# A streamed graph product followed by a routed feed-forward layer: start, last block and order of the output turns are rearranged

### What does this kernel compute?

```python
def _layernorm(x, axis=-1, eps=1e-05):
    m = jnp.mean(x, axis=axis, keepdims=True)
    v = jnp.var(x, axis=axis, keepdims=True)
    return (x - m) / jnp.sqrt(v + eps)
...
    def _L0_gnn_ref(user_feat, item_feat, adj, W_item, b_item, W_user, b_user):
        h = item_feat @ W_item.T + b_item
        b = user_feat @ W_user.T + b_user
        return jax.nn.relu(adj @ h + b)
...
    def _L0_ffn_ref(h, gate_w, gate_b, w1, b1, w2, b2):
        ...
        logits = x @ gate_w + gate_b
        probs = jax.nn.softmax(logits, axis=-1)
        idx = jnp.argmax(probs, axis=-1)
        ...
        buf = jnp.zeros((E, C, D), dtype=h.dtype).at[idx, pos_safe].set(x, mode='drop')
        hmid = jax.nn.relu(jnp.einsum('ecd,edf->ecf', buf, w1) + b1[:, None, :])
        ybuf = jnp.einsum('ecf,efd->ecd', hmid, w2) + b2[:, None, :]
        y_tok = ybuf[idx, pos_g] * (prb * kept)[:, None]
        ...
    x = x + _L0_gnn_ref(_layernorm(x, axis=-1), L0_gnn_item_feat, adj, L0_gnn_W_item, L0_gnn_b_item, L0_gnn_W_user, L0_gnn_b_user)
    x = x + _L0_ffn_ref(_layernorm(x, axis=-1)[None], L0_ffn_gate_w, L0_ffn_gate_b, L0_ffn_w1, L0_ffn_b1, L0_ffn_w2, L0_ffn_b2)[0]
```

### What does the change do?

At the beginning, the weights and the first item unit are loaded by ScalarE's queue instead of SyncE's, the first chunk is split in two halves with the two halves' products released one by one, the first unit of h is split ahead of the first chunk, and TensorE runs 24 bf16 products of 128 x 128 on a buffer of ones before the weights arrive. In block 19, both norms' scaling moves from VectorE (`tensor_scalar` with mean and 1/std) to ScalarE (`Identity` with scale 1/std and a bias that VectorE makes), the first norm comes ten chunks earlier, and the split of the first expert's weights moves behind the block. In the units of the experts, the high part of the ReLU of units 0 and 1 is copied by VectorE instead of being made by ScalarE, the count of the last block moves behind the first products of unit 3, and the turns of finished outputs stand in the middle of a unit's first products instead of behind them.

```diff
...
 PER_ROW = 26
+WARM = 24
 RAW = 8
...
         def _(sp):
-            sp.dma_start(wgt[:], weights).then_inc(wgt_in, 16)
 
...
                             sp.dma_start(cst[:], const).then_inc(consts_in, 16)
-                        if c <= 2:
+                        if c in (1, 2):
                             load_item(c)
...
                     act.wait_ge(chunk_done, freed(u, c, SPLIT))
+                if n == 0:
+                    nc.scalar.activation(a_hi[0][:, 0:U], raw[0][:, 0:U], ACT.Copy).then_inc(half_ready, 1)
+                    nc.scalar.activation(a_hi[0][:, U:], raw[0][:, U:], ACT.Copy).then_inc(hi_ready, 1)
+                    return
                 nc.scalar.activation(a_hi[n % SPLIT][:], raw[n % RAW][:], ACT.Copy).then_inc(hi_ready, 1)
...
 
+            def norm_1(u, par):
+
+                act.wait_ge(shift1_ready, 1)
+                act.wait_ge(xn1_turned, u)
+                for j in range(TJ):
+                    last = nc.scalar.activation(xn1[:, j, :], xin[par][:, j, :], ACT.Identity, scale=rstd1[:, j:j + 1], bias=shift1[:, j:j + 1])
+                last.then_inc(xn1_ready, 1)
+
+            def norm_2(v):
+
+                act.wait_ge(shift2_ready, 1)
+                for j in range(TJ):
+                    last = nc.scalar.activation(pay[v % 2][:, j, XN:W], pay[v % 2][:, j, 0:D], ACT.Identity,
+                                                scale=rstd2[:, j:j + 1], bias=shift2[:, j:j + 1])
+                last.then_inc(xn2_ready, 1)
+
             def exp_(v):
...
                 for c in range(FULL):
+                    if first and c == 0:
+                        h_high(0)
                     split_high(u, c)
-                    if first and c <= 2:
+                    if first and c in (1, 2):
                         h_high(c)
-                    elif first and c % 2 == 0:
+                    elif first and c % 2 == 0 and c > 2:
                         h_high(c // 2 + 1)
...
                     if u == NB - 1:
+                        if c == 18:
+                            norm_2(u - 1)
+                        if c == 25:
+                            norm_1(u, par)
                         for e in range(SOON - 1):
...
                             std_2(u - 1)
-                    if c == (27 if u < NB - 1 else 35):
+                    if c == (27 if u < NB - 1 else 30):
                         copy_xn1t(u)
...
 
+            act.dma_start(wgt[:], weights).then_inc(wgt_in, 16)
+            act.dma_start(itm[0][:, 0:CT * P], item_t[:, 0:CT * P]).then_inc(itm_full[0], 16)
             act.wait_ge(set_up, 1)
...
                     o = B1 + e * FC + f
-                    if f < NS:
+                    if f < NS and s >= 2:
                         nc.scalar.activation(hh[s % HR][:, f, 0:n], ps_1[f][:, 0:n], ACT.Relu,
...
 
+            nc.vector.memset(ones_b[:], 1.0).then_inc(ones_set, 1)
             nc.vector.memset(raw_rest[:], 0.0).then_inc(zeroed, 1)
...
             nc.vector.memset(carry[:], 0.0).then_inc(set_up, 1)
-            nc.vector.memset(ones_b[:], 1.0)
             dve.wait_ge(set_up, 1)
...
             def split_low(u, c):
+                n = order(u, c)
+                if n == 0:
+                    dve.wait_ge(half_ready, 1)
+                    nc.vector.tensor_tensor(a_lo[0][:, 0:U], raw[0][:, 0:U], a_hi[0][:, 0:U].bitcast(f32), ALU.subtract).then_inc(half_ready, 1)
+                    dve.wait_ge(hi_ready, 1)
+                    nc.vector.tensor_tensor(a_lo[0][:, U:], raw[0][:, U:], a_hi[0][:, U:].bitcast(f32), ALU.subtract).then_inc(lo_ready, 1)
+                    return
                 dve.wait_ge(hi_ready, u * CHUNKS + (c + 1))
-                n = order(u, c)
                 nc.vector.tensor_tensor(a_lo[n % SPLIT][:], raw[n % RAW][:], a_hi[n % SPLIT][:].bitcast(f32),
...
                 dve.wait_ge(rstd1_ready, u + 1)
+                if u == NB - 1:
+                    nc.vector.scalar_tensor_tensor(out=shift1[:], in0=mv1[:, :, 0], scalar=-1.0, in1=rstd1[:],
+                                                   op0=ALU.mult, op1=ALU.mult).then_inc(shift1_ready, 1)
+                    return
                 if u >= 1:
...
                 dve.wait_ge(std2_ready, v + 1)
+                if v == NB - 1:
+                    dve.wait_ge(xn2_ready, v)
                 nc.vector.reciprocal(rstd2[:], std2[:]).then_inc(rstd2_ready, 1)
...
             def norm_2(v):
+                if v == NB - 2:
+                    nc.vector.scalar_tensor_tensor(out=shift2[:], in0=mv2[:, :, 0], scalar=-1.0, in1=rstd2[:],
+                                                   op0=ALU.mult, op1=ALU.mult).then_inc(shift2_ready, 1)
+                    return
                 for j in range(TJ):
...
                           place=35, address=36, slots=37)
-            FINAL = dict(add_x1t=6, stats_2=13, norm_2=16, norm_1=32, gate=17, softmax=20, choose=20, count_rows=21,
+            FINAL = dict(add_x1t=6, stats_2=13, norm_2=16, norm_1=22, gate=17, softmax=20, choose=20, count_rows=21,
                          place=24, address=25, slots=26)
...
                 for c in range(FULL):
+                    if first and c == 0:
+                        h_low(0)
                     split_low(u, c)
-                    if first and c <= 2:
+                    if first and c in (1, 2):
                         h_low(c)
-                    elif first and c % 2 == 0:
+                    elif first and c % 2 == 0 and c > 2:
                         h_low(c // 2 + 1)
...
                             soon_pages(slice(0, NATA), pages_early)
-                        if c == 36:
-                            w_low(0)
                 lower_rest(u)
...
                 dve.wait_ge(relu_done, s * FC + NS)
-                dve.wait_ge(hh_ready, (s + 1) * NS)
                 if s >= HR:
                     dve.wait_ge(down_made, s - HR + 1)
+                if s < 2:
+                    nc.vector.tensor_copy(hh[i][:, :, 0:n], hr[i][:, 0:NS, 0:n]).then_inc(hh_copied, 1)
+                    dve.wait_ge(hh_copied, s + 1)
+                else:
+                    dve.wait_ge(hh_ready, (s - 1) * NS)
                 nc.vector.tensor_tensor(hl[i][:, :, 0:n], hr[i][:, 0:NS, 0:n], hh[i][:, :, 0:n].bitcast(f32),
...
             v = NB - 1
+            w_low(0)
+            x_low(0)
             w_low(1)
-            x_low(0)
-            w_low(2)
             add_x1t(v)
...
             stats_2(v)
+            w_low(2)
             x_low(2)
...
                     pe.wait_ge(hlo_ready, unit_of(c) + 1)
-                pe.wait_ge(lo_ready, u * CHUNKS + (c + 1))
+                if u == 0 and c == 0:
+                    pe.wait_ge(half_ready, 2)
+                else:
+                    pe.wait_ge(lo_ready, u * CHUNKS + (c + 1))
                 if c == 0 and not (type(u) is int and u < 2):
...
                     t = c * CT + k
+                    if t == 1 and u == 0:
+                        pe.wait_ge(lo_ready, 1)
                     hi, lo = a_hi[n][:, k * U:(k + 1) * U], a_lo[n][:, k * U:(k + 1) * U]
...
                     products(u, par, c)
-                    if c == (23 if u < NB - 1 else 31):
+                    if c == (23 if u < NB - 1 else 25):
                         turn_xn1(u)
-                    if c == (30 if u < NB - 1 else 36):
+                    if c == (30 if u < NB - 1 else 30):
                         user_part(u, par)
...
                             turn_x1(u - 1)
-                        if c == (31 if u < NB - 1 else 20):
+                        if c == (31 if u < NB - 1 else 21):
                             count(u - 1)
...
 
+            pe.wait_ge(ones_set, 1)
+            for _ in range(WARM):
+                nc.tensor.matmul(downs[:, 0:P], ones_b[:], ones_b[:], start=True, stop=True)
             pe.wait_ge(wgt_in, 16)
...
             turn_x(4)
+            up(3)
             count(v)
             for s in range(3, S):
-                up(s)
-                for t in finished(s):
-                    turn_y(t)
+                if s > 3:
+                    up(s, range(0, 2))
+                    for t in finished(s):
+                        turn_y(t)
+                    up(s, range(2, FC))
                 down(s - 1)
...
 
+                if v == NB - 2:
+                    pool.wait_ge(xn2_ready, v + 1)
                 wait_alone(pool, slots_ready, v + 1)
...
```

More of the change, by code:

```diff
@@ L141, in program @@
         rstd2 = sb("rstd2", [TP, TJ])
+        shift1 = sb("shift1", [TP, TJ])
+        shift2 = sb("shift2", [TP, TJ])
         logit = sb("logit", [TP, TJ, E])
@@ L256, in program @@
         xn2_ready = sem("xn2_ready")
+        shift1_ready, shift2_ready = sem("shift1_ready"), sem("shift2_ready")
         route = sem("route")
@@ L260, in program @@
         placed, summed, set_up = sem("placed"), sem("summed"), sem("set_up")
-        h_added = sem("h_added")
```

(2 more changed lines are left out.)

### Where does the old version spend its time?

One profiled execution on the slowest core, in us unless ns is written; L12 is line 12 of the kernel. 1 busy time (PEld: TensorE's weight loads), 2 busy tenths in 40 slices (PEclk: granted clock), 3 DMA queues, 4 the chain that ended last, 5 costly groups with the idle time before them and its releaser, 6 DMA issues. The chain is left out here.

```text
span 1345.0 us, 19113 instructions
## 1 busy us (share of the span) xinstructions
PE 1318.4 (98%) x6132; PEld 1078.6 (80%) x6132; DVE 1193.1 (89%) x2144; ACT 1042.0 (77%) x1316; POOL 252.8 (19%) x198
## 2 busy tenths in 40 slices
PE   8999999999999999999999999999999999999996
PEld 7888878888888888788888878888887787788885
DVE  7999999999999999999999999999999999755453
ACT  6777878788787887878878788787877777777784
POOL 0000110202202012020210102102021021276776
PEclk9999999999999999999999999999999999999998
DMA  9999999999999999999999999999999999584651
GB/s 356 379 360 376 400 366 384 378 371 400 370 389 376 367 404 366 377 376 366 400 363 390 365 373 399 360 392 366 368 395 354 397 361 399 152 249 136 173 162 35
DMA packets 174529, 462.42 MB, mean 344 GB/s; under 512 B 27013, under 2 KB 65209, under 8 KB 174428
## 3 DMA queue, kind: packets, MB, share of 16 engines
q1 hardware_dynamic: 160604, 449.32, 90.2%
q0 software_dynamic: 13824, 11.88, 3.0%
HBM read 434.48 MB, written 31.52 MB: 346 GB/s over the span
## 5 line engine op out<-in xcount | busy, mean ns | idle before, releaser
L479 ACT ACTIVATE a_hi<-raw 128x1000 fp32r<-128x1000 f32 x780 | 796.5, 1037 | 211.6 <-PE acc L1006 120.5
L664 DVE TENSOR_TENSOR a_lo<-raw,a_hi 128x1000 fp32r<-128x1000 f32 x780 | 897.4, 1194 | 31.8 <-ACT a_hi L479 26.5
L1004 PE MATMUL acc<-a_hi,h_hi 128*128 128x500 f32 x1560 | 627.5, 402 | 4.2 <-DVE a_lo L664 3.9
L1005 PE MATMUL acc<-a_lo,h_hi 128*128 128x500 f32 x1560 | 610.4, 391 | 0.0
L1006 PE MATMUL acc<-a_hi,h_lo 128*128 128x500 f32 x1560 | 605.7, 388 | 0.0
L1004 PEld LDWEIGHTS acc<-a_hi,h_hi 128*128 128x128 f32 x1560 | 294.1, 189 | 86.2 <-DVE a_lo L664 23.9
L1006 PEld LDWEIGHTS acc<-a_hi,h_lo 128*128 128x128 f32 x1560 | 293.9, 188 | 60.4
L1005 PEld LDWEIGHTS acc<-a_lo,h_hi 128*128 128x128 f32 x1560 | 293.5, 188 | 57.1 <-issue 4.4
L1168 POOL DMA_INDIRECT slots<-pay,slot_i x80 | 134.4, 1680 | 940.7 <-DVE slot_i L790 865.3
L1187 POOL DMA_INDIRECT out<-nat_b x64 | 64.9, 1014 | 26.5 <-issue 14.9
L914 DVE TENSOR_TENSOR hl<-hr,hh 128x896 fp32r<-128x896 f32 (+1 forms) x33 | 31.4, 950 | 39.6 <-ACT hr L580 39.6
(11 more groups left out here) (128 smaller groups left out, 945.5 us busy)
## 6 DMA issues: line engine op xcount, KB each, us to landing
raw<-adj_main SPq DMA_DIRECT2D x780, 500.0 KB, 7.1
y_all<-yt SPq DMA_DIRECT2D x23, 224.0 KB, 2.0
xt<-x_t SPq DMA_DIRECT2D x20, 250.0 KB, 6.8
early<-item_t SPq DMA_DIRECT2D x19, 256.0 KB, 6.6
xin<-x_in SPq DMA_DIRECT2D x20, 224.0 KB
out<-pay SPq DMA_DIRECT2D x20, 224.0 KB
nat_a<-slots SPq DMA_DIRECT2D x16, 225.8 KB, 3.1
nat_b<-slots SPq DMA_DIRECT2D x16, 225.8 KB, 5.5
```

The lines of the kernel that those rows point to most:

```text
L479: nc.scalar.activation(a_hi[n % SPLIT][:], raw[n % RAW][:], ACT.Copy).then_inc(hi_ready, 1)
L664: nc.vector.tensor_tensor(a_lo[n % SPLIT][:], raw[n % RAW][:], a_hi[n % SPLIT][:].bitcast(f32), ALU.subtract).then_inc(lo_ready, 1)
L1004: nc.tensor.matmul(acc[par], wh, hi, start=(t == 0), stop=False)
L1005: nc.tensor.matmul(acc[par], wh, lo, start=False, stop=False)
```

### How long did it take before?

| quantity | value |
|---|---|
| time, median of 3 runs | 1346.25 us (1346.08 to 1350.01) |
| time of the profiled execution | 1346.86 us |
| span of the profiled execution | 1345.0 us |
| TensorE busy | 1318.4 us (98%) |
| VectorE busy | 1193.1 us (89%) |
| ScalarE busy | 1042.0 us (77%) |
| GpSimd busy | 252.8 us (19%) |
| DMA, mean over the span | 344 GB/s, 462.42 MB |

### What did the forecast say?

TensorE was taken to set the pace where the change acts, with little to spare. The terms 2 + 1.5 + 2.5 - 0.5 were summed to 5.5 to 6 us gained, giving 1340.5 us; range 1335.5 to 1345.5.

### Faster or slower?

The kernel needs nearly the same time, 0.36% more.

The changed kernel takes 1352.81 us (median of 20 runs, 1348.54 to 1361.33) against 1347.55 us of the kernel before (20 runs): a ratio of 1.0036, 95% interval 1.0023 to 1.0048. It is slower. The profiled execution has a span of 1351.5 us against 1345.0.

A forecast was written before the change was run, and what follows sets the result against it.

The forecast's parts named there:

- taking block 19's norms off VectorE: Block 19: moving eight norm operations to ScalarE, which has room, takes away TensorE's waits for VectorE's low parts; 1.5 us gained.
- The named wait of 0.78 us: Block 19: TensorE waits 0.78 us for VectorE's low parts, with smaller gaps around it; moving the norms takes these away.
- The change brings the first chunk about 1 us forward: Beginning: earlier chunk, its way through ScalarE and VectorE halved; the first product starts some 2 us sooner than at 9.20.
- Warms TensorE: Beginning: with TensorE warmed, six products and two units of h run at the full rate, another 1.5 us or so.
- 2 of the 3.5 us will last: Stream: VectorE and the transfers set its pace by 20 to 30 us, so 2 us of the beginning's 3.5 are kept.
- Two idle times close, 2.5 us: Between stream and experts: TensorE's idle 1.17 us for unit 0's relus and 1.38 us for the count both close.
- The turns inside the products: nothing: Expert units: the turns change an order in which TensorE already had no visible gap, so nothing is gained.
- The way to a slower end that was named: Expert units: turns wait for ScalarE's output, 0.3 us late in 30 units, costing 9 us: 1349.5 us; slower given 0.07.

### Why was the prediction wrong?

It said 1340.5 us, faster by 5.5 to 6 us; measured were 1352.81 against 1347.55 us, slower by 5.3.

**The step that failed first, and the main cause: taking block 19's norms off VectorE was put down as a gain of 1.5 us with nothing against it.** The sum took VectorE's work there as something that only TensorE waits for. But VectorE, with the first norm gone from its place, subtracts without a break, and GpSimd's scatter of block 18's rows stands still meanwhile. The third scatter grew from 5.42 to 9.87 us; the first load of the first expert's rows was issued 4.4 us later (1155.71, not 1151.31), TensorE idled 4.31 us for them and then ran at a granted clock of 0.50, where it had been 1.00. With two pauses of VectorE as the only difference, a memset of 0.06 us and a wait each, the scatter took 2.10 us and the kernel 1347.11 us, 5.7 us less than the changed kernel. And with nothing moved in the kernel before but that norm, ten chunks earlier and still on VectorE, the scatter took 13.03 us and the kernel 1357.13 us, 9.1 us more than the kernel before beside it. So neither ScalarE's added work nor the transfers did it. The rows that would have told were in GpSimd's timeline of the kernel before, which the prediction left out: the third scatter of block 18 already took 5.42 us where those of other blocks take 1.9, and ended 1.14 us behind the start of the reciprocal that the change moved forward together with the norm.

**The gain itself, "1.5 us", was about right, by other waits than the one named.** The named wait of 0.78 us for a chunk's low part stayed, 0.77 us. It does not come from the norms: ScalarE had stood 1.52 us for that chunk's transfer in the changed kernel (1.84 us in the kernel before), and VectorE was at the page table, 1.4 us, when the high part was ready. What went were 0.43 us for the normed rows, which now come earlier, and 0.87 us for the row sums of the count, which now stands one chunk later. From the end of block 18 to the place of the first turn, TensorE took 56.7 us instead of 58.1; with the pauses added it took 56.8, with the old beginning as well 56.8, and with only the first loads put back on one queue 57.6. Even with the pauses most of that is lost again to the rows of the first expert (0.90 us of waiting), so that block 19 took 59.6 us against 59.9 (58.8 and 60.0 in the two other kernels with pauses).

**"The change brings the first chunk about 1 us forward", and so 2 us at the end: the chunk came, but it was not what was needed first.** It landed 1.1 us sooner, at 5.33 us and not 6.44. But the weights and the first item unit, issued at the same moment on a second queue, landed 4.8 us after their issue and not 2.9, and 5.6 us and not 2.8. The item products, which the first chunk's products need as well, started at 6.90 us and not 4.08, and ScalarE, whose list now has the item features ahead of the chunk, split the chunk's first half only at 9.08. The first product came at 10.54 and not 9.20. With the pauses in both and these two loads back on one queue, ahead of the chunk, block 0 ended at 83.54 us where it had ended at 85.26. The Trainium skill (DMA: Bandwidth & Descriptors, "Rules for kernel authors") says that DMAs issued from several engines all run on the same 16 DMA engines and interleave, which saves issue time only; the landings above agree.

**"Warms TensorE": it did not.** 24 products from 1.05 to 3.79 us were followed by 3.1 us of idling in the changed kernel, and by 0.32 and 1.95 us with these loads back on one queue; in both, the stream's first products took 0.62 us. The stream ran at 0.39 us a product from 15.61 in the changed kernel, from 13.63 with the loads on one queue, and from 13.19 in the kernel before.

**"2 of the 3.5 us will last" was not tested, as there was no gain to keep.** Of 1.7 us lost by the end of block 0, 1.05 us stood at the end of block 18, in one execution of each kernel. But two executions of the old beginning, of kernels that are the same up to there, ended block 18 at 1097.67 and 1098.48, and the kernel with the pauses and the loads on one queue at 1095.20; so how much of a loss or gain at the beginning lasts is not shown.

**"Two idle times close, 2.5 us": the mechanism was right, the size was not.** They went from 1.17 to 0.57 us and from 1.38 us (for the count) to 0.92 us (now for the ReLU of unit 2). The first was put down to the ReLUs of unit 0; its row names no engine, but in either kernel it ends 0.1 us behind the low part of unit 1's rows, whose high part ScalarE made only behind those ReLUs. From the end of block 19 to the first product of unit 4 of the experts took 19.6 us with the pauses and 20.5 us before: 0.9 us were won.

**"The turns inside the products: nothing" was about right.** From unit 4's first product to the end took 166.8 and 167.0 us in the two kernels with the old order and 167.2 to 168.2 us in the four with the new one, so there is no gain, and perhaps a small loss.

**The way to a slower end that was named**, turns that wait for ScalarE's output in every unit, did not occur: TensorE shows no such wait between 1190 and 1320 us. The chance of 0.07 for a slower end was thus met by another way than the one it was given for.

### What carries over to other kernels?

Before an operation is moved off a busy engine, look at what else uses the moments at which that engine now stops: here a reciprocal with a wait, and the norm behind it, broke what became ten microseconds of subtractions without them, and a memset of 0.06 us with a wait does the same. When an engine's run gets denser, compare the durations of the other engines' instructions in that stretch with the same instructions elsewhere; a scatter of 5.42 us beside others of 1.9 us was the sign. And a second queue did not speed up the transfers that were needed first: issued beside a chunk that was needed later, the weights landed after 4.8 us instead of 2.9.

### What did the runs show of the hardware?

GpSimd's indirect DMA, once it is caught behind VectorE's subtractions of one SBUF tile from another, does not get in between two of them when they follow without a wait. It waited through 4, 8 and 12 of them (kernel before, changed kernel, norm moved in the kernel before, the 12 with the two of the weights), and ended 1.14, 1.08 and 1.03 us behind the start of the instruction at which the run was broken; with the pause it was 1.12 us. The break can be very short: in the changed kernel the instruction that ended the wait started 1.16 us behind the one ahead of it, where the others follow each other every 1.11 us. That reading rests on 0.05 us in one trace; the pauses, of 0.11 us from the memset's start to the next subtraction's, show it twice. Not every scatter is caught: the fourth ran beside subtractions in 1.19 us in the kernel before.

The Trainium skill (GPSIMD Engine Reference, "Specifications") says that GpSimd's SBUF interfaces are shared with VectorE, with contention from VectorE instructions that have two SBUF inputs; the runs agree, with 9.87 us beside the unbroken run and 2.10 with a break in it. The Trainium skill also says (SBUF — State Buffer, "SBUF: two separate sides") that the shared port pair is held for a whole instruction while the other engine blocks; here the scatter stood still over a whole run of instructions, up to 12 us, so the measurement goes further than the page. Whether the pair is held throughout or taken anew by each instruction, the runs do not show. That it is the second SBUF operand that matters, and not a busy VectorE as such, was not tried. There is a hint: in the kernel before, the scatter ended at 1145.84 while VectorE was at the norm (1144.90 to 1146.21), which reads one tile. A run of equally dense instructions with one operand would tell.

The list of the granted clock shows 1.00 in the first 14 us of the kernel before, while products took 0.62 us instead of 0.39. Products of the same shape took 0.62 us where the list shows 0.50, from 1160.95 in the changed kernel; so the durations speak for the lower level in the first microseconds, and the list does not show it.
